# A relational graph network: layer 1 staged over several batches, with a row of ones in x transposed

### Which function is being tuned?

```python
def _layernorm(x, axis=-1, eps=1e-05):
    m = jnp.mean(x, axis=axis, keepdims=True)
    v = jnp.var(x, axis=axis, keepdims=True)
    return (x - m) / jnp.sqrt(v + eps)
...
    def _L1_gnn_ref(feat, adj, W, a_1, a_2, a_12, W_1, W_2):
...
        h = jnp.matmul(feat, W)
        Ax = jnp.matmul(h, a_1)
        Ay = jnp.matmul(h, a_2)
        A_xy = jnp.matmul(jnp.matmul(h, a_12), jnp.swapaxes(h, 1, 2))
        logits = jnp.swapaxes(Ax, 1, 2) + Ay + A_xy
        e = jax.nn.leaky_relu(logits, negative_slope=ALPHA)
        e = jnp.where(adj > 0, e, NEG_INF)
        attention = jax.nn.softmax(e, axis=-1)
        h_prime = jnp.matmul(attention, feat)
        h_out = jnp.matmul(feat, W_1) + jnp.matmul(h_prime, W_2)
        return jax.nn.elu(h_out)
...
    x = _layernorm(x + _L0_gnn_ref(...), axis=-1)
    x = _layernorm(x + _L1_gnn_ref(x, adj, ...), axis=-1)
    x = _layernorm(x + _L2_gnn_ref(x, adj, ...), axis=-1)
    x = _layernorm(x + _L3_gnn_ref(x, adj, ...), axis=-1)
```

### Which lines change?

Layer 1 becomes a loop over steps t: batch t is transposed and gets its mask for layer 3, batch t-1 its products, logits and maximum, batch t-2 its softmax and z product, batch t-3 its elu and sum, batch t-4 its statistics and norm. ScalarE copies xT in place of VectorE. A normed x sums to zero over its features, so the last feature is minus the sum of the others: the weights are multiplied by `center` in the preparation, which takes the last feature out, and row 127 of xT holds ones. Through that row the a_2 term comes with the last column of `bil`, and the four matmuls with wa2 are gone. VectorE sets the row of ones once. Layer 2's prologue comes after step 16, and the last three steps of layer 1 stand before each of layer 2's first three steps.

```diff
...
         body(b, b % 2, b // 2)
 
 
-def later_layers(eng, layer1, layer2, layer3):
-
-
-    every_batch(eng, layer1, before=True, after=1)
+def later_layers(layer1, layer2, layer3):
+
+
+    for t in range(BATCHES + 1):
+        layer1(t)
     for t in range(-4, 0):
         layer2(t)
-    layer1(BATCHES + 1, 1, BATCHES // 2)
+    for t in range(3):
+        layer1(BATCHES + 1 + t)
+        layer2(t)
     two_layers(layer2, layer3)
 
 
 def two_layers(layer2, layer3):
 
-    for t in range(GRAPHS):
+    for t in range(3, GRAPHS):
         layer2(t)
     for t in range(-AHEAD, GRAPHS + BEHIND):
         layer2(GRAPHS + AHEAD + t)
...
+        w12c = sb("w12c", [128, 2 * D])
...
         add(hg_w["loop"][:, D:2 * D], nat["L0_gnn_W_loop"], gT["loop"][:], p)
         first = len(prep)
 
-        w1_at = add(w1T[:], nat["L1_gnn_W"])
+        w1_at = add(w1T[:], nat["L1_gnn_W"], center[:])
+        for half in range(2):
+            add(w12c[:, cols(half)], center[:], w12[:, cols(half)])
         a12_at = add(a12T[:], nat["L1_gnn_a_12"])
         gT_at = {k: add(gT[k][:], nat[f"L0_gnn_Wg_{k}"]) for k in ("fwd", "bwd")}
         for k in ("fwd", "bwd"):
...
         add(kT_w[:], nat["L2_gnn_Wk"])
         add(vT_w[:], nat["L2_gnn_Wv"])
         oT_at = add(oT_w[:], nat["L2_gnn_Wo"])
-        add(bil[:], w1T[:], a12w[:], a12w_at)
+        add(bil[:, 0:D - 1], w1T[:], a12w[:, 0:D - 1], a12w_at)
+        add(bil[:, D - 1:D], w1T[:], a_cols[:, 1:2], w1_at)
         bvo_at = add(bvo[:], qk_bias[:, 3:4].broadcast_to([128, 128]), oT_w[:], oT_at)
         add(wa1[:], w1T[:], a_cols[:, 0:1].broadcast_to([128, 128]), w1_at)
-        add(wa2[:], w1T[:], a_cols[:, 1:2].broadcast_to([128, 128]), w1_at)
         for k in ("fwd", "bwd"):
             add(hg_w[k][:, D:2 * D], nat[f"L0_gnn_W_{k}"], gT[k][:], gT_at[k])
 
...
+            nc.gpsimd.memset(center[:], 0.0)
...
+            select(center[:], [[0, 128]], 1 - D, fill=-1.0)
+            select(center[:], [[-1, 128]], 0)
+            select(center[:], [[1, 128]], 2 - 2 * D, fill=0.0)
...
-                norm_pool(pool, 1, b, s, turn)
+            def layer1(t):
+                b = t - 4
+                if real(b):
+                    norm_pool(pool, 1, b, b % 2, b // 2)
 
...
-            def layer1(b, s, turn):
-                if real(b - 2):
-
-                    act.wait_ge(sem("L1_z"), b - 1)
-                    need(act, sem("L1_y_done"), b - 3)
-                    nc.scalar.activation(elu[s][:], z1[s][:], ACT.Relu, scale=-1.0).then_inc(sem("L1_neg"), 1)
-                    act.wait_ge(sem("L1_neg"), b - 1)
-                    nc.scalar.activation(elu[s][:], elu[s][:], ACT.Exp, scale=-1.0).then_inc(sem("L1_elu_exp"), 1)
-                if real(b):
-
+            def layer1(t):
+                b = t - 1
+                if real(b):
                     act.wait_ge(sem("L1_u_mm"), b + 1)
                     need(act, sem("L1_logits_mm"), b - 1)
-                    nc.scalar.activation(uT[s], bank[1], ACT.Identity, bias=wa1[:, 0:1]).then_inc(sem("L1_uT"), 1)
-                if real(b - 1):
-                    act.wait_ge(sem("L1_max"), b)
-                    need(act, sem("L1_pT_mm"), b - 2)
+                    nc.scalar.activation(uT[b % 2], bank[1], ACT.Identity, bias=wa1[:, 0:1]).then_inc(sem("L1_uT"), 1)
+                b = t - 2
+                if real(b):
+                    s = b % 2
+                    act.wait_ge(sem("L1_max"), b + 1)
+                    need(act, sem("L1_pT_mm"), b - 1)
                     for g in range(G):
-                        last = nc.scalar.activation(e1[1 - s][:, cols(g)], lk[1 - s][:, cols(g)], ACT.Exp,
-                                                    bias=nm1[1 - s][:, g:g + 1], accum_out=den1[1 - s][:, g:g + 1])
+                        last = nc.scalar.activation(e1[s][:, cols(g)], lk[s][:, cols(g)], ACT.Exp,
+                                                    bias=nm1[s][:, g:g + 1], accum_out=den1[s][:, g:g + 1])
                     last.then_inc(sem("L1_exp"), 1)
-                if real(b - 1):
-                    act.wait_ge(sem("L1_pT_mm"), b)
-                    need(act, sem("L1_z_mm"), b - 2)
-                    nc.scalar.copy(pT1[1 - s], bank[4]).then_inc(sem("L1_pT"), 1)
-                if real(b):
-
+                b = t - 3
+                if real(b):
+                    act.wait_ge(sem("L1_z"), b + 1)
+                    need(act, sem("L1_y_done"), b - 1)
+                    nc.scalar.activation(elu[b % 2][:], z1[b % 2][:], ACT.Relu, scale=-1.0).then_inc(sem("L1_neg"), 1)
+                b = t - 1
+                if real(b):
+                    act.wait_ge(sem("L1_logits_mm"), b + 1)
+                    need(act, sem("L1_leaky"), b - 1)
+                    nc.scalar.mul(small_t[b % 2][:], bank[2], ALPHA).then_inc(sem("L1_scaled"), 1)
+                b = t - 2
+                if real(b):
+                    act.wait_ge(sem("L1_pT_mm"), b + 1)
+                    need(act, sem("L1_z_mm"), b - 1)
+                    nc.scalar.copy(pT1[b % 2], bank[4]).then_inc(sem("L1_pT"), 1)
+                if real(t):
+                    act.wait_ge(sem("L1_xT_mm"), t + 1)
+                    need(act, sem("L1_logits_mm"), t - 1)
+                    if t == 0:
+                        act.wait_ge(sem("ones_row"), 2)
+                    nc.scalar.copy(xT[t % 2][0:D - 1, :], bank[0][0:D - 1, :]).then_inc(sem("L1_xT"), 1)
+                b = t - 1
+                if real(b):
+                    s = b % 2
                     act.wait_ge(sem("L1_xw_mm"), b + 1)
                     need(act, sem("L1_z_mm"), b - 1)
                     need(act, sem("L1_z"), b - 1)
...
                             last = nc.scalar.copy(v3(dst[s][:, cols(i, 2 * D)], 2),
                                                   v3(bank[3 + 2 * i], 2)[:, :, cols(half)])
                     last.then_inc(sem("L1_xw"), 1)
-                if real(b):
-                    act.wait_ge(sem("L1_logits_mm"), b + 1)
-                    need(act, sem("L1_leaky"), b - 1)
-                    nc.scalar.mul(small_t[s][:], bank[2], ALPHA).then_inc(sem("L1_scaled"), 1)
+                b = t - 3
+                if real(b):
+                    act.wait_ge(sem("L1_neg"), b + 1)
+                    nc.scalar.activation(elu[b % 2][:], elu[b % 2][:], ACT.Exp, scale=-1.0).then_inc(sem("L1_elu_exp"), 1)
 
             def layer2(t):
                 b, j = t // G, t % G
...
+            for s in range(2):
+                nc.vector.memset(xT[s][96:128, :], 1.0).then_inc(sem("ones_row"), 1)
...
-            def layer1(b, s, turn):
-                if real(b - 2):
-
-                    dve.wait_ge(sem("L1_elu_exp"), b - 1)
-                    nc.vector.scalar_tensor_tensor(elu[s][:], z1[s][:], 0.0, elu[s][:], ALU.max, ALU.add)\
-                      .then_inc(sem("L1_elu"), 1)
-                if real(b - 2):
-                    y_slot_free(dve, 1, b - 2)
-                    dve.wait_ge(sem("L1_elu"), b - 1)
-                    nc.vector.scalar_tensor_tensor(yb[s][:], elu[s][:], -1.0, x_of(b - 2), ALU.add, ALU.add)\
-                      .then_inc(sem("L1_y_done"), 1)
-                    stats_dve(dve, 1, b - 2, s)
-                if real(b + 1):
-                    dve.wait_ge(sem("L1_xT_mm"), b + 2)
-                    need(dve, sem("L1_logits_mm"), b)
-                    nc.vector.tensor_copy(xT[1 - s][:], bank[0]).then_inc(sem("L1_xT"), 1)
-                if real(b - 1):
-                    dve.wait_ge(sem("L1_exp"), b)
-                    nc.vector.reciprocal(rd1[1 - s][:], den1[1 - s][:]).then_inc(sem("L1_rden"), 1)
-                if real(b - 1):
-
-                    dve.wait_ge(sem("L1_rden"), b)
-                    dve.wait_ge(sem("L1_z_mm"), b)
-                    for g in range(G):
-                        last = nc.vector.scalar_tensor_tensor(z1[1 - s][:, cols(g)], bank[6][:, cols(g)], rd1[1 - s][:, g:g + 1],
-                                                              xw1[1 - s][:, cols(g)], ALU.mult, ALU.add)
-                    last.then_inc(sem("L1_z"), 1)
-                if real(b):
+            def layer1(t):
+                if real(t):
+                    nc.vector.tensor_scalar(mask2[:, bass.ts(t, W)], adj_of(t), 0.0, MASKED, ALU.is_equal, ALU.mult)\
+                      .then_inc(sem("mask2_made"), 1)
+                b = t - 4
+                if real(b):
+                    stats_dve(dve, 1, b, b % 2)
+                b = t - 1
+                if real(b):
+                    s = b % 2
                     dve.wait_ge(sem("L1_scaled"), b + 1)
                     need(dve, sem("L1_exp"), b - 1)
                     nc.vector.tensor_tensor(lk[s], bank[2], small_t[s][:], ALU.max).then_inc(sem("L1_leaky"), 1)
                     dve.wait_ge(sem("L1_leaky"), b + 1)
                     nc.vector.tensor_reduce(nm1[s][:], v3(lk[s], G), AX.X, ALU.max, negate=True).then_inc(sem("L1_max"), 1)
```

(85 more changed lines are left out.)

### What did one profiled run look like?

The page is one execution under the profiler, slowest core; times in us unless marked ns, Lnnn a source line. Parts: engine busy times, 40 slices in busy tenths (PEclk is TensorE's granted clock), DMA queues, the critical chain, the costliest instruction groups (busy, mean ns, idle before and its releaser), DMA issues.

```text
span 767.7 us, 17876 instructions
## 1 busy us (share of the span) xinstructions
PE 677.0 (88%) x6525; PEld 510.2 (66%) x6525; DVE 610.3 (80%) x1562; ACT 545.4 (71%) x949; POOL 448.4 (58%) x486
## 2 busy tenths in 40 slices
PE   3999599999669999999999998789999999999973
PEld 2787477777535666666666666667777777777752
DVE  3699568888847788888888887598888888888882
ACT  0555277777727877787777776388888888888882
POOL 5387413343335456656766666176777667776685
PEclk9999899999958999999999999899999999999996
DMA  8900000000000000000000000000000000000001
GB/s 229 272 2 1 1 1 1 2 1 2 1 0 1 2 1 2 2 1 2 2 2 2 2 1 2 1 2 1 16 15 22 24 15 17 15 22 23 15 15 42
DMA packets 28888, 14.94 MB, mean 19 GB/s; under 512 B 1920, under 2 KB 28800, under 8 KB 28800
## 3 DMA queue, kind: packets, MB, share of 16 engines
q1 hardware_dynamic: 25344, 12.59, 5.9%
q10 hardware_dynamic: 3456, 1.20, 0.7%
HBM read 9.59 MB, written 4.19 MB: 18 GB/s over the span
## 4 chain that ended last, share of the span: by engine, by line
PE 53%; DVE 20%; issue 10%; ACT 9%; POOL 4%; POOLq 2%; DMA 1%; DVEq 1%; ACTq 0%
PE pair L963 19%; PE pair L1091 5%; PE quad L1060 4%; ACT loopm L691 3%; PE pair L1152 3%; DVE arena L941 3%; DVE nmx L947 3%; PE pair L1071 3%; PE pair L1065 2%; PE pair L1029 2%; DVE bn L537 2%; DVE z L861 2%; PE pair L1077 2%; PE quad L1023 2%; POOL arena L608 2%
## 5 line engine op out<-in xcount | busy, mean ns | idle before, releaser
L594 POOL TENSOR_TENSOR arena<-arena,nmx 128x1024 f32<-128x1024 f32 x64 | 121.3, 1895 | 90.3 <-DVE nmx L887 88.6
L608 POOL TENSOR_TENSOR arena<-arena,nmx 128x1024 f32<-128x1024 f32 x64 | 121.3, 1895 | 81.3 <-DVE nmx L947 81.3
L963 PE MATMUL pair<-identf,arena 128*128 128x128 f32 x1088 | 151.6, 281 | 0.5 <-ACT arena L785 0.5
L506 POOL TENSOR_TENSOR ln<-ln,neghalf 128x4 f32<-128x4 f32 x64 | 66.1, 1033 | 131.1 <-DVE ln L546 131.1
L963 PEld LDWEIGHTS pair<-identf,arena 128*128 128x128 f32 x1088 | 117.7, 142 | 31.4 <-issue 30.3
L512 POOL TENSOR_SCALAR X<-yb,ln 128x128 f32<-128x128 f32 x256 | 111.8, 449 | 11.9 <-issue 11.9
L772 ACT ACTIVATE arena<-quad 128x1024 f32<-128x1024 f32 x64 | 66.1, 1033 | 31.2 <-PE quad L1142 31.2
L880 DVE TENSOR_TENSOR arena<-quad,mask 128x1024 f32<-128x1024 f32 x64 | 77.7, 1215 | 5.2 <-PE quad L1060 4.5
L887 DVE TENSOR_REDUCE nmx<-arena 128x8 f32<-128x1024 f32 x64 | 78.0, 1218 | 1.8
L947 DVE TENSOR_REDUCE nmx<-arena 128x8 f32<-128x1024 f32 x64 | 78.0, 1218 | 1.7
L941 DVE TENSOR_TENSOR arena<-quad,arena 128x1024 f32<-128x1024 f32 x64 | 77.6, 1212 | 0.2 <-issue 0.2
(11 more groups left out here) (193 smaller groups left out, 1447.8 us busy)
## 6 DMA issues: line engine op xcount, KB each, us to landing
X<-in_x SPq DMA_DIRECT2D x16, 256.0 KB, 6.1
arena<-in_adj SPq DMA_DIRECT2D x16, 256.0 KB, 6.6
out<-X SPq DMA_DIRECT2D x16, 256.0 KB, 2.3
nat_all<-in_L_gnn_W ACTq DMA_DIRECT2D x2, 64.0 KB, 4.8
w<-in_L_gnn_W ACTq DMA_DIRECT2D x2, 64.0 KB, 5.5
nat_all<-in_L_gnn_W_loop ACTq DMA_DIRECT2D x1, 64.0 KB, 2.7
nat_all<-in_L_gnn_Wg_loop ACTq DMA_DIRECT2D x1, 64.0 KB, 3.3
hg_bias<-in_L_gnn_b_loop ACTq DMA_DIRECT2D x1, 64.0 KB, 5.0
```

Of the source, the lines that this page charges most:

```text
L594: nc.gpsimd.tensor_tensor(v3(P2[t % 3], HEADS), v3(P2[t % 3], HEADS), nmx2[t % 2][:].unsqueeze(2).broadcast_to([128, HEADS, N]), ALU.add)\
L608: nc.gpsimd.tensor_tensor(v3(p, HEADS), v3(p, HEADS), nmx2[(t - 1) % 2][:].unsqueeze(2).broadcast_to([128, HEADS, N]), ALU.add)\
L963: last = nc.tensor.transpose(dst[:, cols(i)], src[:, cols(i)], identf[:])
```

### What were the times without the change?

| | |
|---|---|
| median of 3 runs | 769.99 us (769.66 to 771.23) |
| the profiled execution: its time, its span | 769.41 us, 767.7 us |
| busy: PE, DVE, ACT, POOL | 677.0, 610.3, 545.4, 448.4 us |
| chain that ended last, by engine | PE 53%, DVE 20%, issue 10%, ACT 9% |
| stretch 115 to 205 us: granted clock of TensorE | 1.00 |
| stretch 205 to 215, 215 to 225, 225 to 245 us: granted clock | 0.76, 0.50, 0.77 |

### Did it help?

The edit saved 3.1% of the run time.

The kernel after took 746.70 us (median of 4 runs, 746.16 to 747.42) against 770.61 us of the kernel before on the same chip (769.66 to 771.63): a ratio of 0.9685, 95% interval 0.9669 to 0.9701, or 23.9 us less. The forecast was 753 us, with a range of 746 to 761 us.

The account below looks back on a forecast made before the run. The prediction took a ring of waits in layer 1, with no engine full, to set the pace. Shorter steps 11.7, start 3 and end 2 us sum to 16.7 us less, so 753 us, range 746 to 761 us.

Parts of the forecast that it names:

- a ring of waits: Middle of layer 1, before the change: waits between engines, none of them full, set the pace of 7.23 us a batch.
- The new step: Layer 1, one batch to the next: 6.45 us, so 15 steps x 0.78 us = 11.7 us less.
- ScalarE's copy: Layer 1: ScalarE copies xT in about 0.58 us (VectorE took 0.69 us), leaving ScalarE at about 6.2 us a batch.
- coupling between two nearly full engines: Layer 1's new step: ScalarE at about 6.2 us and VectorE at about 5.85 us hinder each other, hence 6.45 us.
- The four dropped matmuls: Layer 1, each batch on TensorE: four matmuls fewer, with no time of their own in the forecast.
- The start: Start of layer 1: ScalarE copies the first transposes earlier than VectorE's 90.13 us; 3 us less, after two more preparation products.
- The end: From layer 1's last maximum to layer 2's first masked scores, 18.6 us before: prologue earlier, tail spread; 2 us less.
- The way to the other side: Layer 1: four-batch queues form a new 7.23 us ring, tail work delays layer 2; about 773 us, chance of slower 0.03.

### Why was the prediction right, and where it was off?

The forecast was 16.7 us less (753 us, range 746 to 761 us); measured were 23.9 us less, and 746.70 us lies 0.7 us inside the lower end of the range. The main cause of the 23.9 us: layer 1's step, the time from one batch to the next, fell from 7.26 to 6.03 us, 15 times, which is 18.5 of the 22.0 us between the two profiled spans. It took all three parts of the change. With the old order of stages, and the copy of xT moved to ScalarE and the four a_2 matmuls dropped, the step stayed at 7.30 us and the kernel gained 2.1 us (767.99 against 770.07 us). With the new order alone it was 6.84 us, and the kernel gained 4.4 us (766.00 against 770.39 us). With all of it the kernel gained 23.9 us (746.70 against 770.61 us).

The reason is that a step is as long as its longest limit. A ring is a chain of instructions, each waiting for the one before, that is back at its start one batch later. The old order had a ring of 7.23 us through ScalarE, TensorE and VectorE: exponentials, transposes, logits, z product, z, elu. The new order takes that ring away, and under it lay a ring through TensorE of 6.90 us, with the a_2 matmuls in it, and VectorE's work of 6.45 us, with the copy in it. Put back alone in the kernel after, the matmuls made the step 6.86 us (760.32 us) and the copy 6.43 us (758.58 us). With both gone, three limits lie close together: the ring through TensorE at 6.02 us, VectorE at 5.90 us in most turns (5.96 us on the mean of ten) and ScalarE at 5.80 us, the last two read where half of the products with W_1 and W_2 was left out. With that half gone the step was 5.98 us, so it could hardly fall further. The busy time doesn't show which limit holds: ScalarE was busy for 59.10 of the 60 us from 115 to 175 us in the kernel after, and its limit is the shortest of the three.

Point by point:

- The prediction said that a ring of waits and no full engine set the old step, and that was right. The old order with the copy moved and the a_2 matmuls dropped shows it: from 115 to 175 us TensorE's busy time fell from 54.56 to 48.04 us, VectorE's from 51.79 to 46.00 us, and the step didn't move. The Trainium skill, "Perfetto Trace Analysis", section "Identifying the Most-Contended Engine", says to optimise the engine with the highest occupancy first, with TensorE judged by its MFU and the busy share of its weight loads. By occupancy VectorE (51.79 us, ScalarE 46.48 us, weight loads 46.02 us) came first here, and 5.8 us less of it bought no shorter step; the measurement decides.
- The new step, forecast at 6.45 us, was the term that was mis-sized: it is 6.03 us, so that 15 steps gave 18.5 us and not 11.7 us. Two things went into the 6.45 us. ScalarE's copy was added with its row's 0.58 us, for about 6.2 us of work, but in the kernel after such copies start 0.47 us apart, since the next begins before the last one's row ends; and the scaled copy of the logits, which stood ahead of a wait before the change, had counted with its whole 0.66 us, where with half of the products left out the next copy starts 0.47 us behind it. The step holds all of ScalarE's work in 6.02 us, and it needs 5.80 us. And some 0.25 us was added for coupling between two nearly full engines, of which the runs show none: the step of 6.02 us is the turn of the ring through TensorE, which the prediction did not see. The Trainium skill, "ScalarE: Activation LUTs", section "What ACT_TABLE_LOAD costs", gives an overlap of about 93 ns for activations back to back; the trace is near it for copies, with 0.58 us of row against 0.47 us from start to start, an overlap of 0.11 us.
- The four dropped matmuls had no price in the forecast: its new step came from ScalarE and VectorE alone, and would have been the same with them. Put back alone, they made the step 0.83 us longer and the kernel 13.6 us slower (760.32 against 746.70 us). The range of 746 to 761 us holds both kernels, so that the hit says nothing for this part.
- The start was given 3 us, because ScalarE can copy the first transposed x earlier. In the two profiles it is 3.8 us: ScalarE copies the first xT at 87.83 us, where VectorE came to it at 90.13 us, behind layer 3's weights. It is the copy's gain and not that of the order: with the copy put back on VectorE the first maximum came at 100.37 us, and with the new order alone at 101.70 us, both later than before (99.20 us). The size is not firm. The kernel with all of layer 1 ahead of layer 2's prologue has the same code at its start and came to its first maximum at 96.85 us, not 95.40 us, a gain of 2.4 us; TensorE's granted clock was 0.74 there from 75 to 95 us, and 0.91 in the kernel after.
- The end, with layer 1's last steps spread into layer 2's first ones, was given 2 us and brought nothing. Layer 2's first masked scores come 3.1 us closer to layer 1's last maximum, and layer 2's first steps give 3.2 us back, because VectorE has statistics and sums of layer 1 to do between them. With all of layer 1 ahead of layer 2's prologue the kernel took 745.41 us, no slower than 746.70 us. Whether that order is better by a microsecond stays open: its trace has 2.1 us less there, and the timed runs can't tell the two apart.
- The way to the other side that the prediction named, that queues holding four batches form a new ring of the same 7.23 us, didn't come. There is a new ring, but it is 6.02 us long.

### What carries over to other kernels?

Before work is taken off an engine, find the ring that sets the step: the moved copy and the dropped matmuls were worth 2.1 us in the old order, and 19.3 us (766.00 to 746.70) on top of the new one. List the limits one under the other (each ring, each engine's work from start to start), because a step falls only to the next limit, and a part that looks worthless alone can be the one that is needed with another. Work spread into the first steps of the next stage is not free: count what those steps take longer.

### What did the runs show of the hardware that was not expected?

With all of layer 1 ahead of layer 2's prologue TensorE's granted clock was 0.50 from 195 to 205 us, its lower level of 1.2 GHz, after waits of 1.98 us for the last exponentials and of 2.24 us for ScalarE's copy of layer 2's first xT. Layer 2's first key product took 2.08 us there, at 197.15 us; in the kernel after, coming straight from the loop, it took 1.13 us at 187.86 us. The Trainium skill, "TensorE: Matmul & The Clock Gate", section "What's actually happening", has the low clock as the default that activity lifts, and these two rows fit it. The kernel with the slower product was still no slower as a whole (745.41 and 746.70 us). The kernel after met the low level a little later: layer 2's first query product took 1.95 us at 190.52 us, and layer 1's last z product 2.08 us at 196.57 us, against 1.16 us at 185.59 us for the one before it.
